# Block 1 of keys in one float32 product, the third group of transposes in the bank of two score rows, and another order of work, in a fused attention and mixture-of-experts kernel

## What was changed

Only key block 0 keeps the three-pass product; block 1 joins blocks 2 and 3 as a plain float32 product, so its remainders (of values and of weights) are no longer made, and its values and weights lie in tiles of three blocks (vw13, pT13). The third group of transposes goes to bank 0, which holds score rows 0 and 1; it waits until the next head's rows 0 and 1 have been read, and the scores after it wait until ScalarE has emptied it. ScalarE makes all four exponentials ahead of the three emptyings; VectorE does norms and routing ahead of the inverse sums, makes one inverse per head, and one remainder; GpSimd puts one scatter in three behind the normalising.

```diff
-        vwh = sb("vwh", [128, 2, H * D], F32R)
-        vwl = sb("vwl", [128, 2, H * D], F32R)
-        vw23 = sb("vw23", [128, 2, H * D])
+        vwh = sb("vwh", [128, H * D], F32R)
+        vwl = sb("vwl", [128, H * D], F32R)
+        vw13 = sb("vw13", [128, QT - 1, H * D])
         qT_in = sb("qT_in", [128, 2, T])
...
         pr = sb("pr", [128, 2, PR[QT]])
-        pTh = sb("pTh", [128, 2, 896], F32R)
-        pTl = sb("pTl", [128, 2, 896], F32R)
-        pT23 = sb("pT23", [128, 2, 384])
+        pTh = sb("pTh", [128, 2, T], F32R)
+        pTl = sb("pTl", [128, 2, T], F32R)
+        pT13 = sb("pT13", [128, 2, 768])
         oT = sb("oT", [128, T])
...
         wq_in, wkv_in = carve(pr[:, 1, :], [(1, H * D), (1, 2 * D)])
-        wo_in = vw23[:, 1, :]
-        wvT, wo_sum = carve(p23_flat, [(1, D), (1, H * D // 2)])
-        y_in = [vw23[:, 0, :], vw23[:, 1, :]] + carve(pr_flat, [(1, 2 * T), (1, 2 * T)])
+        wo_in = vw13[:, 2, :]
+        wvT, wo_sum = carve(p13_flat, [(1, D), (1, H * D // 2)])
+        y_in = [vw13[:, 0, :], vw13[:, 1, :]] + carve(pr_flat, [(1, 2 * T), (1, 2 * T)])
         y_in += [w[:, :, :].rearrange("p a n -> p (a n)") for w in (kT_in, qT_in)]
...
         s_bank = [bank[0][:, 0:128], bank[0][:, 128:384], bank[1][:, 0:384], bank[2][:, 0:512]]
-        t_bank = [bank[3], bank[4]]
+        t_bank = [bank[3], bank[4], bank[0]]
         o_bank = bank[5]
...
             def normalise(b, h):
-                pool.wait_ge(dve_ri, 16 * b + 2 * h + 1)
+                pool.wait_ge(dve_ri, 8 * b + h + 1)
                 for qt in range(QT - 1):
...
                         query_parts(b + 1, 0)
                     if not early and s < 3:
-                        dispatch(b - 2, 3 * s, min(3 * s + 3, SCATTERS))
+                        dispatch(b - 2, 3 * s, 3 * s + 2)
                     if early and b == 0 and s > 0:
                         split_expert(s - 1)
                     if early and b == 1 and s < 2:
                         split_expert(H - 1 + s)
+                    if s == 3 and not early:
+                        release(b - 2)
+                    normalise(b, s)
+                    if not early and s < 2:
+                        dispatch(b - 2, 3 * s + 2, 3 * s + 3)
                     if s == 2 and not last:
                         rstds(b + 1, 0)
                     if s == 3 and not (early and b == 0):
                         rstds(b - 1, 1)
-                    if s == 3 and not early:
-                        release(b - 2)
-                    normalise(b, s)
             pool.sem_inc(rows_free, 1)
...
                     if first:
-                        pe.wait_ge(dve_vw, 4)
+                        pe.wait_ge(act_vw, 7)
                     else:
...
                 else:
-                    pe.wait_ge(*{1: (dve_vw, 4 * b + 1), 2: (act_vw, 8 * b + 2), 3: (dve_vw, 4 * b + 2),
-                                 5: (dve_vw, 4 * b + 3), 6: (act_vw, 8 * b + 6)}[n])
+                    pe.wait_ge(*{1: (dve_vw, 2 * b + 1), 2: (act_vw, 8 * b + 2), 3: (act_vw, 8 * b + 3),
+                                 5: (dve_vw, 2 * b + 2), 6: (act_vw, 8 * b + 6)}[n])
                 pairs(b_bank[:, :], cols(xnT, kt * 128, (kt + 1) * 128),
...
                         pe.wait_ge(dve_negs, 32 * b + 4 * h)
+                    if not (isinstance(b, int) and b == 0 and h < 2):
+                        pe.wait_ge(act_pT, 24 * b + 3 * h - 3)
                     pe.wait_ge(dve_q, 8 * b + h + 1)
...
                     pe.wait_ge(pool_pn, 24 * b + 3 * h + 3)
-                if first and j < 2:
+                if j == 2:
+                    if isinstance(b, int) and (b, h) == (B - 1, H - 1):
+                        pe.wait_ge(dve_negs, 4 * H * B)
+                    else:
+                        pe.wait_ge(dve_negs, 32 * b + 4 * h + 6)
+                elif first:
                     pe.wait_ge(dve_wlo, 4)
-                elif j == 1:
-                    pe.wait_ge(act_pT, 24 * b + 3 * h)
                 else:
-                    pe.wait_ge(dve_pTl, 16 * b + 2 * h + (1 if j == 2 else 0))
+                    pe.wait_ge(*((dve_pTl, 8 * b + h) if j == 0 else (act_pT, 24 * b + 3 * h - 1)))
                 blocks = [(kt, qt) for kt in ((0,), (1,), (2, 3))[j] for qt in range(kt, QT)]
                 for n, (kt, qt) in enumerate(blocks):
                     if (kt, qt) == (0, QT - 1):
                         pe.wait_ge(act_pn, 8 * b + h + 1)
-                    last = pe.transpose(t_bank[(3 * h + j) % 2][:, n * 128:(n + 1) * 128],
+                    last = pe.transpose(t_bank[j][:, n * 128:(n + 1) * 128],
                                         pr[:, h % 2, PR[qt] + kt * 128:PR[qt] + (kt + 1) * 128], ident)
                 last.then_inc(pe_t, 1)
...
                 if part == 0:
-                    pe.wait_ge(dve_pTl, 16 * b + 2 * h + 2)
+                    pe.wait_ge(dve_pTl, 8 * b + h + 1)
                     if h % 4 == 0:
                         pe.wait_ge(act_vw, 8 * b + h + 4)
-                        pe.wait_ge(dve_vw, 4 * b + h // 2 + 2)
+                        pe.wait_ge(dve_vw, 2 * b + h // 4 + 1)
                     if h == 0:
                         if isinstance(b, int) and b == 0:
...
                         else:
                             pe.wait_ge(act_oT, b)
-                    at = 0
-                    for kt in range(2):
-                        o, w = o_bank[:, kt * 128:T], slice(h * D, (h + 1) * D)
-                        p = slice(at, at + T - kt * 128)
-                        pe.matmul(o, vwh[:, kt, w], pTh[:, h % 2, p], start=(h == 0 and kt == 0), stop=False)
-                        pe.matmul(o, vwl[:, kt, w], pTh[:, h % 2, p], start=False, stop=False)
-                        pe.matmul(o, vwh[:, kt, w], pTl[:, h % 2, p], start=False, stop=False)
-                        at += T - kt * 128
+                    w = slice(h * D, (h + 1) * D)
+                    pe.matmul(o_bank[:, :], vwh[:, w], pTh[:, h % 2, :], start=(h == 0), stop=False)
+                    pe.matmul(o_bank[:, :], vwl[:, w], pTh[:, h % 2, :], start=False, stop=False)
+                    pe.matmul(o_bank[:, :], vwh[:, w], pTl[:, h % 2, :], start=False, stop=False)
+                    pe.wait_ge(act_pT, 24 * b + 3 * h + 2)
+                    pe.matmul(o_bank[:, 128:T], vw13[:, 0, w], pT13[:, h % 2, 0:384], start=False, stop=False)
                 else:
+                    w = slice(h * D, (h + 1) * D)
                     pe.wait_ge(act_pT, 24 * b + 3 * h + 3)
-                    pe.matmul(o_bank[:, 256:T], vw23[:, 0, h * D:(h + 1) * D], pT23[:, h % 2, 0:256],
-                              start=False, stop=False)
-                    pe.matmul(o_bank[:, 384:T], vw23[:, 1, h * D:(h + 1) * D], pT23[:, h % 2, 256:384],
+                    pe.matmul(o_bank[:, 256:T], vw13[:, 1, w], pT13[:, h % 2, 384:640], start=False, stop=False)
+                    pe.matmul(o_bank[:, 384:T], vw13[:, 2, w], pT13[:, h % 2, 640:768],
                               start=False, stop=(h == H - 1)).then_inc(pe_av, 1)
...
             pe.wait_ge(pool_gu, E)
+            pe.wait_ge(act_pT, 3 * H * B)
             m_transpose(0, 0)
...
                 act.wait_ge(pe_vw, 8 * b + n + 1)
-                dst = vwh[:, kt, :] if kt < 2 else vw23[:, kt - 2, :]
+                dst = vwh if kt == 0 else vw13[:, kt - 1, :]
                 act.copy(dst[:, i * 512:(i + 1) * 512], b_bank[:, :]).then_inc(act_vw, 1)
...
             def normalise(b, h):
-                act.wait_ge(dve_ri, 16 * b + 2 * h + 2)
+                act.wait_ge(dve_ri, 8 * b + h + 1)
                 p = pr[:, h % 2, PR[QT - 1]:PR[QT]]
...
                     act.wait_ge(pe_av, 8 * b + h - 1)
-                dst = (pTh[:, h % 2, 0:512], pTh[:, h % 2, 512:896], pT23[:, h % 2, :])[j]
-                act.copy(dst, t_bank[(3 * h + j) % 2][:, 0:(512, 384, 384)[j]]).then_inc(act_pT, 1)
+                dst = (pTh[:, h % 2, :], pT13[:, h % 2, 0:384], pT13[:, h % 2, 384:768])[j]
+                act.copy(dst, t_bank[j][:, 0:(512, 384, 384)[j]]).then_inc(act_pT, 1)
...
                     exps(b, s, 0)
                     exps(b, s, 1)
+                    exps(b, s, 2)
                     if s in (0, 1, 3, 4, 5):
                         values(b, {0: 0, 1: 2, 3: 4, 4: 6, 5: 7}[s])
+                    exps(b, s, 3)
                     if has_one:
                         evacuate(*one, 0)
-                    exps(b, s, 2)
-                    if has_one:
                         evacuate(*one, 1)
                     if s == H - 1 and not last:
                         project_k(b + 1, 1 - odd)
-                    exps(b, s, 3)
                     if has_one:
                         evacuate(*one, 2)
...
-                i, kt = VW_ORDER[n]
+                i, _ = VW_ORDER[n]
                 half = slice(i * 512, (i + 1) * 512)
                 dve.wait_ge(act_vw, 8 * b + n + 1)
```

(62 more changed lines are left out.)

## The computation

```python
q = (x @ Wq + bq).reshape(Bsz, Tlen, NUM_HEADS, HEAD_DIM)
kv = x @ Wkv + bkv
k, v = (kv[..., :HEAD_DIM], kv[..., HEAD_DIM:])
...
q = q + pe[None, None, :, :]
k = k + pe[None, :, :]
scores = jnp.einsum('bhqd,bkd->bhqk', q, k) * scale
scores = jnp.where(causal[None, None, :, :], scores, jnp.finfo(scores.dtype).min)
probs = jax.nn.softmax(scores, axis=-1)
attn = jnp.einsum('bhqk,bkd->bhqd', probs, v)
out = jnp.transpose(attn, (0, 2, 1, 3)).reshape(Bsz, Tlen, NUM_HEADS * HEAD_DIM)
return out @ Wo
...
gate = jax.nn.silu(jnp.einsum('th,ehi->tei', xf, Wg))
hidden = gate * jnp.einsum('th,ehi->tei', xf, Wu)
out = jnp.einsum('tei,eih,te->th', hidden, Wd, cw)
...
x = x + _L0_attn_ref(_layernorm(x, axis=-1), L0_attn_Wq, L0_attn_bq, L0_attn_Wkv, L0_attn_bkv, L0_attn_Wo)
x = x + _L0_ffn_ref(_layernorm(x, axis=-1), L0_ffn_Wr, L0_ffn_Wg, L0_ffn_Wu, L0_ffn_Wd)
```

## Baseline

| | before |
| --- | --- |
| median of three runs (lowest to highest) | 692.11 us (692.0 to 694.83) |
| the profiled execution: its own time, and its span | 692.43 us, 690.5 us |
| PE busy | 605.9 us, 88% |
| PEld busy | 531.7 us, 77% |
| DVE busy | 503.1 us, 73% |
| ACT busy | 400.2 us, 58% |
| POOL busy | 414.5 us, 60% |
| mean granted TensorE clock | 0.975 |

### One profiled run, no edit

How to read it: one execution, slowest core, us unless ns; L and a number is a source line. 1 busy time by engine, 2 the same in 40 slices (tenths; PEclk the granted TensorE clock), 3 DMA queues, 4 the chain that set the end, 5 groups by cost and what they waited for, 6 DMA issues and landing times.

```text
span 690.5 us, 14178 instructions
## 1 busy us (share of the span) xinstructions
PE 605.9 (88%) x3851; PEld 531.7 (77%) x3852; DVE 503.1 (73%) x1576; ACT 400.2 (58%) x1095; POOL 414.5 (60%) x503
## 2 busy tenths in 40 slices
PE   7899999889878989997898989898899899999950
PEld 6778887778767867775787777777789899999950
DVE  5877787777768787885878787877768655555636
ACT  3777766766565756764665766675554344444420
POOL 4998954785477549646854874684464744444430
PEclk9999999999999999999999999999999999999995
DMA  9211400000000000000000000001012322222229
GB/s 274 64 58 43 116 1 1 13 20 2 2 24 8 0 5 27 0 0 14 20 0 0 24 8 0 13 20 31 1 51 74 86 70 61 61 61 61 63 68 332
DMA packets 34860, 30.78 MB, mean 45 GB/s; under 512 B 4880, under 2 KB 31216, under 8 KB 34800
## 3 DMA queue, kind: packets, MB, share of 16 engines
q1 hardware_dynamic: 30160, 20.51, 10.7%
q0 software_dynamic: 4352, 8.99, 3.8%
q10 hardware_dynamic: 288, 0.66, 0.3%
HBM read 17.93 MB, written 12.21 MB: 44 GB/s over the span
## 4 chain that ended last, share of the span: by engine, by line
PE 50%; DVE 14%; POOL 12%; issue 11%; ACT 7%; DMA 3%; SPq 1%; DVEq 0%; ACTq 0%; POOLq 0%
PE bank L521 8%; PE bank L522 7%; PE bank L525 7%; PE bank L623 6%; PE bank L820 6%; POOL xs_dram L406 4%; ACT pr L904 4%; PE bank L809 3%; POOL pr L428 3%; PE bank L649 2%; POOL qT L421 2%; DVE pTl L1116 2%; ACT pTh L918 2%; DMA wd_sb<-y_dram 1%; PE bank L643 1%
## 5 line engine op out<-in xcount | busy, mean ns | idle before, releaser
L904 ACT ACTIVATE pr<-pr,nmax 128x128 f32<-128x128 f32 (+3 forms) x256 | 144.0, 563 | 134.7 <-DVE nmax L1104 134.5
L428 POOL TENSOR_TENSOR pr<-pr,rinv 128x128 f32<-128x128 f32 (+2 forms) x192 | 116.3, 636 | 32.1 <-DVE rinv L1111 31.4
L623 PE MATMUL bank<-cst,pr 128*128 128x128 f32 x640 | 94.9, 279 | 34.9 <-DVE pTl L1116 28.6
L623 PEld LDWEIGHTS bank<-cst,pr 128*128 128x128 f32 x640 | 71.8, 141 | 61.6 <-DVE pTl L1116 43.5
L496 POOL DMA_INDIRECT y_dram<-pr,wgu_in x72 | 69.2, 962 | 76.3 <-ACT pr L998 71.8
L1104 DVE CUSTOM_DVE_ANT_0 pr<-bank,cst 128x128 f32<-128x128 f32 (+3 forms) x256 | 112.4, 484 | 3.6 <-PE bank L525 1.3
L419 POOL CAST qT<-qT_in 128x512 fp32r<-128x512 f32 x64 | 39.7, 621 | 115.3 <-DVE qT_in L1092 115.1
L1116 DVE TENSOR_TENSOR pTl<-bank,pTh 128x512 fp32r<-128x512 f32 (+1 forms) x128 | 79.5, 622 | 26.2 <-ACT pTh L918 23.1
L421 POOL TENSOR_TENSOR qT<-qT_in,qT 128x512 fp32r<-128x512 f32 x64 | 82.4, 1288 | 5.1
L918 ACT CAST pTh<-bank 128x512 fp32r<-128x512 f32 (+1 forms) x128 | 67.5, 528 | 16.8 <-PE bank L623 16.8
L1092 DVE SCALAR_TENSOR_TENSOR qT_in<-bank,bq_sb,pe_sb 128x512 f32<-128x512 f32 x64 | 47.6, 744 | 37.4 <-PE bank L525 31.0
(11 more groups left out here) (175 smaller groups left out, 1537.1 us busy)
## 6 DMA issues: line engine op xcount, KB each, us to landing
wgu_in<-xs_dram SPq DMA_DIRECT2D x72, 65.0 KB
x_all<-L_attn_x SPq DMA_DIRECT2D x8, 256.0 KB, 5.4
out<-x_all SPq DMA_DIRECT2D x8, 256.0 KB, 6.5
wgu_in<-L_ffn_Wg SPq DMA_DIRECT2D x9, 176.0 KB, 2.3
wgu_in<-L_ffn_Wu SPq DMA_DIRECT2D x9, 176.0 KB, 2.5
wd_sb<-L_ffn_Wd SPq DMA_DIRECT2D x2, 576.0 KB, 5.9
y_dram<-pr,wgu_in POOLq DMA_INDIRECT x72
xs_dram<-payload,slot POOLq DMA_INDIRECT x64, 2.3
```

What stands on the lines that cost most here:

```text
L428: pool.tensor_tensor(p, p, rinv[:, h % 2, qt:qt + 1].broadcast_to((128, (qt + 1) * 128)), ALU.mult).then_inc(pool_pn, 1)
L623: last = pe.transpose(t_bank[(3 * h + j) % 2][:, n * 128:(n + 1) * 128], pr[:, h % 2, PR[qt] + kt * 128:PR[qt] + (kt + 1) * 128], ident)
L904: act.activation(p, p, ACT.Exp, bias=nmax[:, h % 2, qt:qt + 1], scale=-1.0, accum_out=rsum[:, h % 2, qt:qt + 1]).then_inc(act_p, 1)
```

## Measured

Run time went down by 4.9%.

The changed kernel took 658.95 us (median of four runs, 658.54 to 660.9) against 693.47 us before (692.0 to 695.17): ratio 0.9507, 95% interval 0.9472 to 0.9542, so 4.6 to 5.3% faster. The profiled execution took 658.56 us, its span is 656.7 us (before 692.43 and 690.5).

What follows compares the result with a forecast made beforehand. The prediction took TensorE to be close to its limit in the attention but not at it, held by waits for VectorE's remainder pTl. Its sum was 692 - 41 - 3 + 10 = 658 us, range 644 to 676 in 8 of 10 cases.

Steps and rivals of the forecast that it cites:

- The wait of 31.5 us goes, 41 us over all heads: TensorE's weight loads for the third transposes stop waiting for pTl, 0.64 us a step, on the path: 41 us saved.
- The hole that was shown: One TensorE wait ahead of the third transposes, 255.93 to 257.05 us, given as an example of the 0.64 us a step.
- Moving the third scatter: First transposes' 5.3 us wait for GpSimd falls by about half, one scatter of three coming after the normalising: 3 us saved.
- The dearer float32 product, 10 us: On TensorE, 384 columns as one float32 product instead of three passes: 0.15 us more per head, 10 us in all.
- makes later waits shorter: VectorE loses one remainder and one reciprocal per head and half the value remainders, shortening later waits; no size given.
- The rival: Next head's first scores wait until ScalarE empties the third transposes, returning 0.64 us per step: 702 us; unlikely, slower 0.07.

## Looking back

### Why the prediction was right in its time and wrong in its terms

The forecast was 658 us, the kernel took 658.95 us. That is luck: three errors cancel. The bank was priced at 41 us and is worth 14.5 (26.5 too much), the new order of the lists was priced at 3 us (its scatter alone) and is worth 19.5 (16.5 too little), and the float32 product was charged 10 us that it doesn't cost.

- **The main cause.** The third group's own bank and the new order of VectorE's and ScalarE's lists, together. From the kernel before, the bank alone took 692.85 to 678.35 us (-14.5); adding the float32 product left 678.43 us; VectorE's new list with GpSimd's gave 664.8 us (-13.6), and ScalarE's list 658.95 us (-5.9). The last two times are from other chips than the first three; as ratios to the kernel before on the same chip the steps are -15.7, +0.3, -11.4 and -7.4 us, so the shares are known to about 2 us. From the first head's scores to the last's, TensorE's products stood idle for 48.7 us before, 40.1 us with the bank alone and 21.5 us in the changed kernel. The order needs the bank: with the order and the float32 product but the old two banks the kernel took 725.52 us, because the new order makes the remainder pTl later and the third transposes still had to wait for it, 50.4 us between 60 and 440 us, against 20.2 us in the kernel before.

- **"The wait of 31.5 us goes, 41 us over all heads": the step that failed.** The wait was read from TensorE's weight loads, each microsecond was taken for one of the path, and nothing was put down for waits that would come in its place. Weight loads run ahead of the products, and most of their waits, though not the long ones, were hidden behind the products before. The same view of the kernel before, 60 to 440 us, has the products' own wait, 13 times for the loads' 43:

```profile
PE bank L623 <- DVE pTl L1116: 20.2, 13, 4.2
```

  In one plain head step (step 5 of a sequence) the kernel before has, of all TensorE's waits,

```profile
PEld bank L623 <- DVE pTl L1116: 0.2, 1, 0.2
```

  and in one step 3, among others,

```profile
PEld bank L623 <- DVE pTl L1116: 1.7, 1, 1.7
PE bank L623 <- DVE pTl L1116: 1.4, 1, 1.4
```

  Only the second has a wait of the products (PE). The products ahead of the transposes over the whole execution, before and with the bank alone (after the second bar their idle time, and what ended most of it):

```profile
L623 PE MATMUL bank<-cst,pr 128*128 128x128 f32 x640 | 94.9, 279 | 34.9 <-DVE pTl L1116 28.6
```

```profile
L628 PE MATMUL bank<-cst,pr 128*128 128x128 f32 x640 | 91.9, 275 | 18.1 <-POOL pr L428 14.6
```

  So of the 41 us that were forecast some 12 were no wait of the products. The other 28.6 us went (26.0 of them in the attention), and new waits took much of their place there: ahead of the transposes those for GpSimd grew from 6.2 to 14.6 us and those for VectorE's masks from nothing to 3.5 us, and the products stood idle for 5.6 us more elsewhere. All idle time of the products in the attention fell by 8.6 us (48.7 to 40.1) and their busy time by 5.9 us (427.2 to 421.3), which makes the 14.5 us; most of the 5.9 us is the clock, which fell to its lower level (0.5, for some 3.4 us) three times in the attention of the kernel before and never with the bank alone. The page "TensorE: Matmul & The Clock Gate" of the Trainium skill says, in its section "Step-by-step: what each phase is for", that weight loads are pulled ahead of products in flight; the trace agrees, with the 0.2 us wait of a load and no idle product behind it.

- **The hole that was shown was real but not typical.** 1.1 us without a product was read from one step 0 and set beside an average of 0.64 us a step, as if it bore it out. By head steps the holes were in steps 0 and 3: these lost 1.76 and 1.11 us with the bank alone, and steps 4 to 7 at most 0.15 us. Step 3 waited since statistics for a norm, left at the end of VectorE's step 2, stood ahead of its masks (273.92 to 276.23 us in the step shown above): there ScalarE stood 4.0 us for the first mask, so exponentials, emptying and remainder came late in turn.

- **What the bank gained was partly given back to GpSimd.** With the bank alone, steps 1 and 2 grew by 0.74 and 0.32 us: GpSimd, with query parts, three scatters and the normalising in a row, needs 7.41 us from one normalising to the next, and the first transposes wait for it. The forecast kept this wait apart (5.3 us between 60 and 440 us, half to go). With the bank alone it is 12.8 us in the same window, in the changed kernel 6.1 us. Moving the third scatter was priced at 3 us; with the scatter alone put back the kernel took 660.9 us, 2 us more, which the intervals (0.9501 to 0.9559 against 0.9472 to 0.9542) don't separate.

- **"The dearer float32 product, 10 us": right as a duration, wrong as a price.** It costs 0.13 us more (0.64 against 3 x 0.17 us), and head steps that TensorE fills show 0.12 us. But with the three-pass product put back into the changed kernel the time was 660.12 us; and with the bank and the old order it was 678.35 us with the three-pass product and 678.43 us with the float32 product. So it comes to nothing: head steps that wait got shorter, step 1 by 0.75 us. VectorE has less to make, a remainder per head (0.56 us each) and two value remainders per sequence; that this is the reason is argued, as no run takes the remainders away alone. The page "FP8 and Floating Point Precision" of the Trainium skill (TensorE Precision Notes) gives a true float32 product four passes through the array; the trace agrees nearly, 0.64 us against 0.17 us for one pass of the same 384 columns, 3.8 times.

- **The new lists of VectorE and ScalarE had no price.** The forecast said that a lighter VectorE "makes later waits shorter", and counted nothing for what was moved: norms and routing to a place ahead of the inverse, where they no longer hold up the next masks, and the exponentials ahead of the emptyings. With VectorE's old list put back into the changed kernel it took 682.65 us. Part of those 23.7 us comes from mixing an old and a new list, as the remainder then waits 55.7 us for ScalarE's later emptying; 13.6 us is the price measured with ScalarE's list old. With ScalarE's old list alone put back it took 664.8 us, and there VectorE's one inverse waited 65.3 us for exponentials (7.9 us in the changed kernel).

- **The rival** (the next scores wait until ScalarE has emptied bank 0) did not come: between 60 and 440 us the first score products waited 0.3 us in all.

Open: in the 13.6 us GpSimd's list was changed along with VectorE's, and how much of each list's worth depends on the other list is known only from these mixtures.

### What to carry to other kernels

A wait of TensorE's weight loads is no hole by itself: count the idle time of the products, step by step of the pipeline, before an average is multiplied by the number of steps. When one wait is taken away, look which engine is next in the same step (here GpSimd, 7.41 us in one), and price that too. Work that no other engine needs soon belongs where what it delays has time to spare: here routing delayed an inverse by 2 us and TensorE did not wait, where before it had delayed masks. With GpSimd's list this was worth about as much as the freed bank. An order is good only with its buffers and the other engines' orders: the three new lists, with the float32 product, cost 33 us where the bank was still shared.

### What the runs showed that was not expected

The kernel runs sequences in pairs, with a turn of a loop on every engine between pairs. A turn lengthened step 0 of the first sequence of a pair from 9.29 to 14.21 us in the kernel before (two neighbouring sequences), with the bank alone from 8.15 to 11.21 us, and after from 7.63 to 10.56 us. VectorE stood 3.2 us there with nothing in the profile to wait for, and before the change the third transposes waited for it; the kernel before, waits in that step:

```profile
PE bank L623 <- DVE pTl L1116: 4.2, 1, 4.2
DVE qT_in L1092 <- issue: 3.2, 1, 3.2
```

With its own bank the wait there is for the masks and 1.5 us long, and the turn costs 3.06 us instead of 4.92. In the next turn of the same executions it costs 3.03 us instead of 4.15. Much of both differences is the clock. TensorE behind that hole in the kernel before, at a granted clock of 0.51 from 195.4 to 198.8 us:

```profile
195.00 0.62 PE L623 MATMUL bank<-cst,pr 128*128 128x128 f32 x3 [4.17 <-DVE pTl L1116]
195.42 1.07 PE L649 MATMUL bank<-pT,vw 128*128 128x256 f32 x2
...
198.82 0.39 PE L525 MATMUL bank<-xnT,wq_sb 128*128 128x512 f32 x1
```

The same products in a plain step 0 of the same execution:

```profile
257.43 0.60 PE L649 MATMUL bank<-pT,vw 128*128 128x256 f32 x2
...
259.25 0.39 PE L525 MATMUL bank<-xnT,wq_sb 128*128 128x512 f32 x1
```

From the first start to the last these took 3.40 us and 1.82 us. So the hole cost TensorE twice: its own 4.17 us, and 1.6 us for products at the lower clock behind it. With the bank alone the hole ahead of the third transposes was 1.46 us in that turn, and the clock stayed at its higher level; with the float32 product added it was 1.53 us, and the clock fell. Which holes bring the clock down is not shown by these runs.
